# A two-layer attention kernel: wide mask products, values in halves, late loads, another order of quads and one load of layer two's weights

**Trace summary.** One profiled execution on the slowest core, in us unless ns is written; L12 is line 12 of the kernel. 1 busy time (PEld: TensorE's weight loads), 2 busy tenths in 40 slices (PEclk: granted clock), 3 DMA queues, 4 the chain that ended last, 5 costly groups with the idle time before them and its releaser, 6 DMA issues.

```text
span 90.3 us, 3266 instructions; the slowest of 8 cores (87.1 to 90.3 us)
## 1 busy us (share of the span) xinstructions
PE 68.6 (76%) x1490; PEld 49.8 (55%) x1490; DVE 43.4 (48%) x98; ACT 25.5 (28%) x40; POOL 6.2 (7%) x13
## 2 busy tenths in 40 slices
PE   5993998990049985993799989794299999899500
PEld 5963746770049965782796977453043645464100
DVE  0050295000886200079700998199910599919550
ACT  0639534992300055000082008200710002601020
POOL 7391000000000000000000000000000000020020
PEclk9999999999955599999999999999966999999999
DMA  1549998999951000111110000000000000000303
GB/s 20 180 148 304 388 294 214 307 234 291 324 215 52 0 7 0 14 12 15 13 16 4 7 0 11 0 7 0 0 0 0 7 0 0 11 0 7 116 0 116
DMA packets 6718, 7.53 MB, mean 83 GB/s; under 512 B 2864, under 2 KB 5168, under 8 KB 6576
## 3 DMA queue, kind: packets, MB, share of 16 engines
q1 hardware_dynamic: 5840, 6.64, 24.8%
q10 hardware_dynamic: 864, 0.68, 2.7%
HBM read 6.66 MB, written 0.52 MB: 80 GB/s over the span
## 4 chain that ended last, share of the span: by engine, by line
PE 44%; issue 23%; DVE 16%; DMA 7%; ACT 4%; ACTq 1%; POOLq 1%; POOL 1%
PE sc L364 10%; PE tx L324 9%; DMA w_sb<-in_w 7%; PE pv L414 6%; DVE mp L679 4%; PE tx L316 4%; PE tx L443 4%; ACT pT L572 3%; PE sc L389 3%; PE tx L332 2%; PE tx L307 2%; DVE ot L734 2%; PE sc L375 1%; DVE mT L702 1%; DVE tr L709 1%
## 5 line engine op out<-in xcount | busy, mean ns | idle before, releaser
L679 DVE TRANSPOSE_TENSOR_REDUCE mp<-sc 128x32 f32<-128x1024 f32 x12 | 14.3, 1228 | 22.3 <-PE sc L375 15.6
L572 ACT ACTIVATE pT<-sc 128x1024 f32<-128x1024 f32 x12 | 11.6, 1025 | 24.5 <-PE sc L389 24.5
L324 PE MATMUL tx<-xT_sb,wq_sb 128*128 128x128 f32 x64 | 8.7, 284 | 3.6 <-issue 2.3
L414 PE MATMUL pv<-pT,v1b 64*32 64x64 f32 x512 | 6.9, 240 | 5.6 <-issue 5.6
L324 PEld LDWEIGHTS tx<-xT_sb,wq_sb 128*128 128x128 f32 x64 | 7.6, 191 | 4.7 <-issue 2.7
L414 PEld LDWEIGHTS pv<-pT,v1b 64*32 64x32 f32 x512 | 5.9, 112 | 7.2 <-issue 6.9
L443 PE MATMUL tx<-wo_sb,o 128*128 128x512 f32 x16 | 9.3, 712 | 0.4 <-DVE o L739 0.4
L389 PE MATMUL sc<-mT,few_sb 128*128 128x128 bf16 x96 | 6.4, 219 | 1.4 <-DVE mT L702 1.4
L389 PEld LDWEIGHTS sc<-mT,few_sb 128*128 128x128 bf16 x96 | 5.8, 98 | 2.8 <-DVE mT L702 2.1
L655 POOL TENSOR_TENSOR rstd<-vare,minus_half 128x1 f32<-128x1 f32 x2 | 1.1, 553 | 79.1 <-DVE vare L764 79.1
L364 PE MATMUL sc<-qm,k 32*32 32x256 f32 x256 | 6.3, 404 | 0.0
(11 more groups left out here) (89 smaller groups left out, 89.6 us busy)
## 6 DMA issues: line engine op xcount, KB each, us to landing
wq_sb<-in_wq SPq DMA_DIRECT2D x2, 512.0 KB, 12.8
wo_sb<-in_wo SPq DMA_DIRECT2D x1, 1024.0 KB, 13.5
mk_sb<-in_mask SPq DMA_DIRECT2D x4, 128.0 KB, 7.8
cT_sb<-in_cT SPq DMA_DIRECT2D x1, 512.0 KB, 7.8
wkv_sb<-in_wkv SPq DMA_DIRECT2D x1, 512.0 KB, 8.6
xT_sb<-in_xT SPq DMA_DIRECT2D x1, 512.0 KB, 10.7
lora_b_sb<-in_lora_b SPq DMA_DIRECT2D x2, 256.0 KB, 13.4
xn_sb<-in_xn SPq DMA_DIRECT2D x2, 256.0 KB, 10.5
```

Of the source, the lines that this page charges most:

```text
L324: mm(X[:, r * P:(r + 1) * P], wq_sb[:, k, r, :], xT_sb[:, k, tokens], start=(r == 0 and k == 0), stop=False)
L414: last = mm(to, v1b[rows, j, blk, :], p[rows, cols], start=(khi == 0), stop=(khi == 1))
L572: f(pT[:, q % 2, half * 2 * H:(half + 1) * 2 * H], SC[:, half * 2 * H:(half + 1) * 2 * H], ACT.Exp, scale=scale).then_inc(ac_ex, 1)
L679: v.tensor_reduce(mp[:, 2 * half:2 * half + 2].rearrange("p g k e -> p (g k e)"), SC[:, half * 2 * H:(half + 1) * 2 * H].rearrange("p (b q ...
```

**Old kernel.**

| | before |
|---|---|
| time, median of 3 runs | 92.17 us (91.86 to 92.64) |
| the profiled execution: its own time | 92.14 us |
| the profiled execution: span of the slowest core (core 6) | 90.3 us |
| spans of the 8 cores | 87.1 to 90.3 us |
| TensorE busy | 68.6 us (76%), 1490 matmul instructions |
| VectorE busy | 43.4 us (48%) |
| ScalarE busy | 25.5 us (28%) |
| chain of waits, largest shares | TensorE 44%, issue 23%, VectorE 16%, DMA 7% |
| DMA | 7.53 MB, 6.66 MB of it read from HBM |
| last matmul record ends | 84.79 us |

**Reference program.**

```python
def L0(x, c):                                   # (32, 64, 512)
    lin = lambda t, W, A, B: t @ W + 2.0 * (t @ A @ B)
    q, k, v = heads(lin(x, Wq, Aq, Bq), 32), heads(lin(c, Wk, Ak, Bk), 8), heads(lin(c, Wv, Av, Bv), 8)
    k, v = repeat(k, 4), repeat(v, 4)
    return x + lin(merge(softmax(q @ k.T / sqrt(16)) @ v), Wo, Ao, Bo)

def L1(x, c, masks):                            # 8 heads of 8, chunks of 64 tokens
    qh, kh, vh = (proj(c, W, b) for W, b in thirds(W_in, b_in))     # over the 64 channels
    scores = qh @ kh.T / sqrt(8) + where(masks_of_the_keys > 0, 0, -1e9)
    out = ((softmax(scores) @ vh) @ W_out.T + b_out) * masks + x
    return (out - mean(out)) * rsqrt(var(out) + 1e-5)
```

**Modification.** The mask term of layer two's scores was 32 products of 3 rows by 32 columns of weights for each quad; it becomes 4 products of 6 rows by 128 columns, whose flags come from a new input, laid out for it on the host. `values` is split in two halves, with projections or output products between them. The projections of pair one for layer two and its load of `cn` come later, and so do the loads of the masks by token, of `xn`, `wo` and the last low-rank matrix; they wait for steps of TensorE. Layer one's quads stand third and fourth, where they stood fourth and fifth. Layer two's weights come in one load, where there were two.

```diff
 B_SELF, B_NEG = 0, 4 * P
-QUADS = [("second", 0, 0), ("second", 0, 1), ("second", 1, 0), ("first", 0, 0), ("first", 1, 0), ("second", 1, 1)]
+FEW = B_NEG + 2 * CH
+QUADS = [("second", 0, 0), ("second", 0, 1), ("first", 0, 0), ("first", 1, 0), ("second", 1, 0), ("second", 1, 1)]
     with ExitStack() as ctx:
...
         selF_sb = few_sb[:, B_SELF:B_SELF + 4 * P].rearrange("p (h k) -> p h k", h=4)
-        neg_sb = few_sb[:, B_NEG:B_NEG + CH]
+        neg_sb = few_sb[:, B_NEG:B_NEG + 2 * CH].rearrange("p (k q) -> p k q", k=2)
...
         mk_sb = sb("mk_sb", [P, PAIRS, H])
-        flags = sb("flags", [P, PAIRS, H], BF16)
+        key_mask_sb = sb("key_mask_sb", [P, FLAGS])
+        flags = sb("flags", [P, PAIRS, 2, P], BF16)
...
             sp.dma_start(cn_sb[:, 0, HALF:], cn[0:P, HALF:]).then_inc(ld_cn[1], 16)
-            load_mask(0)
-            sp.dma_start(cn_sb[:, 1], cn[P:2 * P]).then_inc(ld_cn[2], 16)
+            sp.dma_start(key_mask_sb[:], key_mask).then_inc(ld_keys, 16)
             sp.dma_start(cT_sb[:], cT).then_inc(ld_c, 16)
...
             sp.dma_start(lora_b_sb[:, 2 * P:2 * P + H], lora_b[:, 2 * P:2 * P + H]).then_inc(ld_bq, 16)
-            load_mask(1)
             sp.dma_start(consts_sb[:], consts).then_inc(ld_consts, 16)
-            for j in range(PAIRS):
-                sp.dma_start(xn_sb[:, j], xn[j * P:(j + 1) * P]).then_inc(ld_xn, 16)
-            sp.dma_start(wo_sb[:], wo).then_inc(ld_wo, 16)
-            sp.dma_start(lora_b_sb[:, 2 * P + H:], lora_b[:, 2 * P + H:]).then_inc(ld_bo, 16)
+            sp.wait_ge(pe_st, 2)
+            sp.dma_start(cn_sb[:, 1], cn[P:2 * P]).then_inc(ld_cn[2], 16)
             sp.wait_ge(ac_v0, PAIRS)
...
                                          .rearrange("p (r d) -> p r d", r=4)).then_inc(ld_v0, 16)
+            load_mask(0)
+            sp.wait_ge(pe_fold, 4)
+            load_mask(1)
+            for j in range(PAIRS):
+                sp.dma_start(xn_sb[:, j], xn[j * P:(j + 1) * P]).then_inc(ld_xn, 16)
+            sp.wait_ge(pe_st, 3)
+            sp.dma_start(lora_b_sb[:, 2 * P + H:], lora_b[:, 2 * P + H:]).then_inc(ld_bo, 16)
+            for half in range(2):
+                sp.dma_start(wo_sb[:, 2 * half:2 * half + 2], wo[:, 2 * half:2 * half + 2]).then_inc(ld_wo[half], 16)
...
-            def project_v0():
-                for j in range(PAIRS):
-                    tokens = slice(j * P, (j + 1) * P)
-                    for k in range(KT):
-                        mm(X[:, tokens], cT_sb[:, k, tokens], wkv_sb[:, k, 1, :], start=(k == 0), stop=False)
-                    mm(X[:, tokens], low_c[:, tokens], bv_sb, start=False, stop=True).then_inc(pe_v0, 1)
+            def project_v0(j):
+                tokens = slice(j * P, (j + 1) * P)
+                for k in range(KT):
+                    mm(X[:, tokens], cT_sb[:, k, tokens], wkv_sb[:, k, 1, :], start=(k == 0), stop=False)
+                mm(X[:, tokens], low_c[:, tokens], bv_sb, start=False, stop=True).then_inc(pe_v0, 1)
...
                 if layer == "second":
-                    pe.wait_ge(dv_flags, j + 1)
+                    pe.wait_ge(dv_flags, 1)
                     pe.wait_ge(ld_few, 16)
-                    for khi in range(2):
-                        for r in range(GROUPS):
-                            rows = slice(r * QD, r * QD + PARTS)
-                            for c in range(4):
-                                keys = (cq * 4 + c) * CH + khi * QD
-                                last = mm(SC[c * QD:(c + 1) * QD, r * H + khi * HALF:r * H + (khi + 1) * HALF],
-                                          flags[rows, j, keys:keys + QD],
-                                          neg_sb[rows].unsqueeze(1).to_broadcast([PARTS, 4, CH]), start=False,
-                                          stop=(khi == 1), skip_group_check=True)
+                    for r in range(GROUPS):
+                        rows = slice(r * QD, r * QD + 2 * PARTS)
+                        last = mm(bank(r), flags[rows, j, cq],
+                                  neg_sb[rows].unsqueeze(2).to_broadcast([2 * PARTS, 2, 4, CH]), start=False,
+                                  stop=True, skip_group_check=True)
                 last.then_inc(pe_st, 1)
...
-            def values(q):
+            def values(q, half):
                 layer, j, cq = QUADS[q]
-                if layer == "second":
-                    pe.wait_ge(ac_v1, 2 * j + 2)
-                else:
-                    pe.wait_ge(ld_v0, 16 * 8 * PAIRS)
-                for r in range(GROUPS):
-                    if r % 2 == 0:
-                        pe.wait_ge(ac_ex, 2 * q + r // 2 + 1)
+                if half == 0:
+                    if q:
+                        pe.wait_ge(dv_tr, TURNED[q - 1])
+                    if layer == "second":
+                        pe.wait_ge(ac_v1, 2 * j + 2)
+                    else:
+                        pe.wait_ge(ld_v0, 16 * 8 * PAIRS)
+                        pe.wait_ge(ld_consts, 16)
+                pe.wait_ge(ac_ex, 2 * q + half + 1)
+                for r in (2 * half, 2 * half + 1):
                     p = pT[:, q % 2, r * H:(r + 1) * H]
...
                                           p[rows, khi * HALF:(khi + 1) * HALF], start=(khi == 0), stop=(khi == 1))
-                if layer == "first":
-                    pe.wait_ge(ld_consts, 16)
+                if layer == "first" and half == 1:
                     for khi in range(2):
...
                             last = mm(V[r * QD:(r + 1) * QD, HALF:H], ones_sb, p, start=(khi == 0), stop=(khi == 1))
-                last.then_inc(pe_pv, 1)
+                if half == 1:
+                    last.then_inc(pe_pv, 1)
...
-            def outputs0(j, reps):
+            def outputs0(j, reps, opens=False):
                 for r in reps:
-                    mm(OUT[j][:], o0[:, j, r].rearrange("p b q -> p (b q)"), wo_sb[:, r], start=False, stop=False,
+                    mm(OUT[j][:], o0[:, j, r].rearrange("p b q -> p (b q)"), wo_sb[:, r], start=opens, stop=False,
                        skip_group_check=True)
...
-            pe.wait_ge(ld_w1[0], 16)
+            pe.wait_ge(ld_w1, 16)
             pe.wait_ge(ld_cn[0], 16)
...
             project_k1(HALF, H, 0, V[:, 0:HALF])
-            pe.wait_ge(ld_w1[1], 16)
             project_v1(0, TX)
             scores(0)
-            pe.wait_ge(ld_cn[2], 16)
-            pe.wait_ge(ac_k1, 2)
-            project_k1(0, H, 1, V[:, 0:H])
             pe.wait_ge(ac_v1, 2)
-            project_q1(0, H, 1, X[:])
-            pe.wait_ge(ac_qm, 4)
-            pe.wait_ge(ac_k1, 3)
-            project_v1(1, V)
             pe.wait_ge(ld_a, 16)
...
             low_rank(0, T[:, 0:HALF], [cT_sb[:, k, :] for k in range(KT)])
+            project_k0()
             fold(0)
-            project_k0()
+            project_v0(0)
             scores(1)
-            pe.wait_ge(ac_v1, 4)
-            values(0)
-            pe.wait_ge(ac_qm, 8)
-            project_v0()
-            fold(1)
+            pe.wait_ge(ac_qm, 4)
+            values(0, 0)
+            project_v0(1)
+            values(0, 1)
             pe.wait_ge(ld_x, 16)
...
             project_q0(0, range(2))
-            scores(2)
-            pe.wait_ge(dv_tr, 1)
-            values(1)
+            fold(1)
             pe.wait_ge(ld_wq[1], 16)
...
             finish_q0(0)
-            fold(2)
+            scores(2)
+            values(1, 0)
+            pe.wait_ge(ld_cn[2], 16)
+            project_k1(0, H, 1, T[:, 0:H])
+            values(1, 1)
             pe.wait_ge(ac_q0, 1)
             project_q0(1, range(2))
-            scores(3)
-            pe.wait_ge(dv_tr, 2)
-            values(2)
+            fold(2)
+            pe.wait_ge(ac_k1, 3)
+            project_q1(0, H, 1, T[:, 0:H])
             project_q0(1, range(2, 4))
             finish_q0(1)
+            scores(3)
+            values(2, 0)
+            pe.wait_ge(ac_qm, 8)
+            pe.wait_ge(ac_q0, 2)
+            project_v1(1, TX)
+            values(2, 1)
             fold(3)
-            pe.wait_ge(ld_consts, 16)
+            pe.wait_ge(ac_v1, 4)
             mm(T[:, 0:1], w1bias_sb, b1v_sb, **ONE).then_inc(pe_bias, 1)
-            pe.wait_ge(ac_q0, 2)
+            pe.wait_ge(dv_on, 1)
+            outputs1(0, 0, opens=True)
             pe.wait_ge(dv_on, 2)
-            outputs1(0, 0, opens=True)
+            outputs1(0, 1)
             scores(4)
-            pe.wait_ge(dv_tr, 3)
-            values(3)
-            outputs1(0, 1)
+            values(3, 0)
+            pe.wait_ge(dv_on, 3)
+            pe.wait_ge(dv_beff, 1)
+            low_rank(2, T[:, 0:P], [o0[:, 0, r] for r in range(KT)])
+            pe.wait_ge(ld_wo[0], 16)
+            outputs0(0, range(1))
+            values(3, 1)
+            outputs0(0, range(1, 2))
             fold(4)
+            pe.wait_ge(ld_wo[1], 16)
+            outputs0(0, range(2, 4))
+            scores(5)
+            values(4, 0)
```

(87 more changed lines are left out.)

**Predicted.** It took TensorE's in-order program, with large holes and two half-clock stretches, to bound the kernel. Gains of 11.1 us less costs of +1, +2 and +0.5 gave net -7.6, from 92.2 to 84.6 us, range 80.5 to 89.5.

**Effect.** Faster: a run takes 6.3% less time than it did.

| | before | after |
|---|---|---|
| time, median | 92.41 us (91.86 to 93.06, 4 runs) | 86.60 us (86.06 to 87.08, 4 runs) |
| ratio | 1 | 0.937 (95% interval 0.928 to 0.946) |
| profiled execution, its own time | 92.14 us | 86.83 us |
| its span, slowest core | 90.3 us (core 6) | 85.0 us (core 4) |
| last matmul record ends | 84.79 us | 79.35 us |

The time fell by 6.3%. The gain is idle time of TensorE: busy time even rose by 1.7 us, and the 5.4 us by which the last matmul ends earlier are less than the 6.7 us of holes that went.

The account below looks back on a forecast made before the run.

Parts of the forecast that it names:

- the large hole: Middle of the first values: the 5.60 us issue hole, read as instructions late behind queued loads, closes, -5.6 us.
- the drain near 20 us: Opening loads: with about 2.6 MB out and 0.26 MB of flags in, traffic drains near 20 us instead of 26.
- a further 2.5 us: Projections and layer one's earlier quads fill waits; the slow output products (3.35 against 1.98 us) run at full clock: -2.5 us.
- The clock term: After the large hole: two groups of eight value projections leave half clock, -2 us; output products' full clock is inside another -2.5.
- four wide products running one after the other: Mask term of each quad: four wide products may run serially where the 32 narrow ones overlapped, +1 us.
- fewer instructions ahead of it: First values: the hole's point of the program moves to about 22 us, with fewer instructions before it; no separate size.
- new holes in the middle: Middle of the kernel: held loads overlap dense stretches, where a quiet queue left 1.90 us of issue, +2 us.
- the start: Opening: the wait for layer two's separate weight load goes, in part replaced by the wait for flags, -1 us.
- the waits between products: Projections fill waits for exponentials and maxima; layer one's quads take the wait ahead of output products; part of -2.5 us.
- the +0.5 for late copies: The new order needs copies and maxima just when ScalarE and VectorE finish them, +0.5 us.

**Why the change made the kernel faster, and what the prediction had right and wrong.**

**The main cause.** TensorE's instructions come from memory in blocks of 128 matmul records, and before the change one block stood behind the opening loads: TensorE stopped for 5.60 us in the middle of the first values, with no semaphore to wait for. The change takes 2.6 MB out of that traffic, which drains at 19 us and not at 27. The packet with the next block then starts 0.7 to 1.2 us after the block before is begun, where it stood 4.8 to 5.6 us behind the loads, and the block is there when TensorE reaches the boundary. Holes of this kind fell from 7.6 to 0.9 us (median of the cores), and the time from 92.41 to 86.60 us, ratio 0.937. With the same program and the loads issued early, the hole came back after the same record, 3.22 us long, and the time was that of the kernel before (ratio 0.996, 0.989 to 1.003).

**Holding loads isn't enough by itself.** The kernel before with 1.8 MB held back had its first hole cut to 1.7 to 3.3 us and was still slower, if anything (1.021, 1.009 to 1.032), since the loads then ran from 45 to 53 us and made a hole of 2.2 to 4.8 us at a later boundary. In the changed kernel the second block of traffic, from 38 to 51 us, met no boundary with a hole on any core; when the same kernel was run again, three cores had holes of 0.2 to 0.8 us at its end. Undoing the wide mask alone, with 112 more matmuls, also took nearly all of the gain (0.991). The parts don't add up. Holding the loads gave nothing in the old program and was needed in the new one; why the 112 matmuls cost as much is only in part accounted for.

**Right: the large hole, and what it is.** The prediction read 5.6 us of issue as instructions late behind the loads, and took off all of it: the block's packet started at 23.47 us before, took 1.21 us, and the matmuls went on 1.5 us later. With the drain near 20 us, it foresaw the place being reached at 22 us; it was 25 us, and at most 0.20 us of the hole is left in the traced run (0.58 us in a second one). That the place came later isn't what saved this step: with 36 idle products in the wait ahead of the key projection it was reached near 22 us, and the hole was 0 to 0.76 us.

**Wrong: the clock.** The prediction took off 2 us for the value projections and 1.4 us of a further 2.5 for the output products, as both would run at full clock. They do (1.16 and 1.94 us, from 2.07 and 3.35). But it didn't ask where the clock would fall instead. The projections of pair one, now later, had filled the gap behind the first scores; TensorE (core 4) now waits 2.25 us for the low-rank weights, and the granted clock is 0.51 from 12.8 to 19.7 us (0.53 to 0.75 on the other cores): the key projection costs 3.75 us, not 1.95, its last two records 1.06, not 0.59, and the fold 1.92, not 1.07. That is 3.1 us, against 3.0 won (0.9 and 0.75 for the two groups of value projections, 1.4 for the output products). The clock term, 3.4 us in the sum, was nil. That idling ahead of the stretch is what made it slow shows with 36 idle products in the gap: the granted clock was 1.00 there, and the key projection took 1.97 us. The Trainium skill, "TensorE: Matmul & The Clock Gate", section "What's actually happening", says that a clock gate passes all or half of the 2.4 GHz pulses to the array, by how busy the engine has been recently. The trace agrees: 0.51 behind the wait, 1.00 with the wait filled.

**What a full clock there is worth.** With 36 idle products in the gap the clock stayed full and TensorE was 2.1 us ahead at 24 us, and all of it was lost again by 53 us, mostly in a hole of 2.07 us at a later boundary: 87.42 us, ratio 0.963. Those products shift the boundaries, and this one came to stand in a denser place, 2.2 us of work behind a wait. Without them it looks otherwise: when the changed kernel was run again, the low-rank weights were there in time on two cores, the key projection took 1.97 us, and these cores kept their lead to the end (spans of 80.3 and 79.8 us, where the slowest core, with a wait of 1.91 us and 3.75 us, had 84.1). So late weights and the clock behind them still cost the slowest core up to some 4 us.

**Wrong: the costs of the mask and of the held loads.** The prediction put +1 us on four wide products running one after the other. They take 0.40 us in all, and scores with mask last 1.82 us against 1.79 with narrow ones: nil. What the mask change does is to take 112 matmuls out of the instruction stream, and that the prediction named only in passing ("fewer instructions ahead of it"): with narrow products in the changed kernel the ratio was 0.991 (0.986 to 0.996). It put +2 us on new holes in the middle; those of before (1.90 and 0.38 us) shrank to 0.97.

**Not shown: the start. Right, in size: the waits between products.** The prediction took off 1 us for one load of the weights, less the wait for the flags. On the slowest cores the first scores end at 10.10 us, from 11.08. But the medians of the cores are 9.77 and 10.38, 10.1 when the changed kernel was run again, and 9.76 in the old program with its late loads held back, which opens as before. TensorE's waits for the other engines from 15 us on came to 5.4 us before (1.35, 0.73, 1.19, 1.79 and 0.38) and 4.2 after (0.78 twice, 0.25 and 2.36), a fall of 1.2 where about 1.1 was forecast; the 2.36 is new and stands at the very end, where TensorE now has nothing left to do while VectorE normalises the last values. From the last values to the end of the span it is 9.2 us, as before (9.3).

**Not in the sum: what the halves cost.** The forecast had no term for splitting the values. Layer one's take 4.32 us of TensorE as halves and 2.27 whole, on every core. With the values whole again holes of 1.29 and 1.11 us came back (1.8 us more in all, median of the cores) and waits grew by 1.25 us, but busy time fell by 2.5 us, and the kernel took 86.26 us, beside 86.03 unaltered. So the halves pay for shorter holes and waits with about as much busy time.

**How near the sum came.** It forecast -7.6 us and -5.8 was measured. The clock's 3.4 us weren't gained, and the new wait of 2.25 us and the 2.05 us of layer one's halves weren't in it, 7.7 us together; against this, 1 us for the mask and 3.3 us for holes (+2 forecast, -1.3 measured) didn't have to be paid, 4.3 us. That the whole missed by only 1.8 us is partly luck, and what else made up the difference isn't split up here. The 1 us for the start isn't shown, the +0.5 for late copies wasn't measured apart, and the order of the quads wasn't undone in a run, so what it gives stays open.

**What to carry to other kernels.**

A hole of "issue" on TensorE in a busy stretch, without a releaser, may be its own instructions: count the matmul records between such holes, and if the distances are near multiples of 128, look at what loads run then. Loads not needed soon are then best held back, but into a stretch where TensorE crosses no boundary or goes through its instructions slowly; held into a dense one, they cost as much again. And when work is moved out of a gap, ask what TensorE does there now, since a wait of 2 us ahead of heavy products made them take twice as long, and on the two cores where it didn't come the whole span was some 4 us shorter than on the slowest. Splitting a step to thin out the program isn't free either: compare the busy time of the parts with that of the whole.

**What the runs showed of the hardware.**

- On a nearly quiet queue, too, a block takes time: its packet mostly starts 0.7 to 1.3 us after the block before is begun (up to 2.2 seen), takes 0.9 us or more, and the matmuls go on about 1.5 us later. Where 128 records ran through in 2.2 to 2.7 us, holes of 0.5 to 2.5 us followed; in 3.1 to 3.5 us, none to 1.2 us.
- Fewer instructions can be worth more than their busy time: 112 narrow products that cost TensorE nothing measurable cost some 5% of the kernel's time here (ratio 0.991 with them, 0.937 and 0.946 without). Holes and a longer end account for less than half of that.
- A program may pay for a block behind its last instruction; that the packet is the cause isn't shown. With the narrow mask products back, six of eight cores moved one more packet 1 to 2 us after the last instruction of the span, and the executions took 2.5 us longer than their span on average, where the changed kernel has 1.8. With the old program and its loads held back, three cores moved such a packet and the difference stayed at 1.8.
- Four products of 6 rows by 128 columns of weights on four different groups of rows overlap: 0.40 us for all four, of 512 columns each, where sixteen products of 128 by 128, also bfloat16, took 1.06 us for as many columns in all.
- Products of one group of output rows run beside those of another: layer one's values took 1.13 us as 32 products into four groups of 32 rows, and 1.08 us as 16 products into two of them.
